# Two-layer graph kernel: neighbours' rows gathered beside the distance search, and a third sweep in plain fp32 that starts inside it

**Trace summary.** The page is one execution under the profiler, slowest core; times in us unless marked ns, Lnnn a source line. Parts: engine busy times, 40 slices in busy tenths (PEclk is TensorE's granted clock), DMA queues, the critical chain, the costliest instruction groups (busy, mean ns, idle before and its releaser), DMA issues.

```text
span 1045.5 us, 11309 instructions
## 1 busy us (share of the span) xinstructions
PE 913.2 (87%) x3315; PEld 611.6 (58%) x3315; DVE 810.2 (77%) x737; ACT 556.8 (53%) x609; POOL 302.7 (29%) x283
## 2 busy tenths in 40 slices
PE   6999999998899999998899999999987766865562
PEld 3444444445677777776666767767653544654452
DVE  7999999999788888848999889898892354654452
ACT  2100000004577777769888788787851454563551
POOL 2100000000120000000231321322314788887883
PEclk9999999999999999999999999999999896888886
DMA  9777777778788888850013534444348875776541
GB/s 333 274 293 282 278 284 277 287 282 330 284 337 333 333 333 335 321 182 0 1 30 71 100 77 83 91 80 90 78 100 206 310 273 185 262 260 228 170 174 46
DMA packets 51353, 216.80 MB, mean 207 GB/s; under 512 B 5888, under 2 KB 14976, under 8 KB 29824
## 3 DMA queue, kind: packets, MB, share of 16 engines
q1 hardware_dynamic: 41216, 203.44, 57.6%
q0 software_dynamic: 4736, 10.49, 3.1%
q10 hardware_dynamic: 5376, 2.56, 0.9%
HBM read 212.27 MB, written 4.19 MB: 207 GB/s over the span
## 4 chain that ended last, share of the span: by engine, by line
PE 35%; issue 28%; POOL 18%; DVE 10%; DVEq 4%; ACT 3%; DMA 1%; POOLq 1%; ACTq 0%; SPq 0%
PE psum L463 17%; POOL gathered L1095 17%; PE psum L361 6%; PE psum L487 6%; PE psum L365 4%; DVE a_lo L862 3%; DVE idx L923 2%; DVEq L922 2%; DVE top L921 2%; ACT a_hi L571 1%; DVEq L926 1%; DMA x_sb<-in_x 1%; PE psum L400 1%; ACT rows L618 1%; DMA scaled_features<-feat_now 0%
## 5 line engine op out<-in xcount | busy, mean ns | idle before, releaser
L862 DVE TENSOR_TENSOR a_lo<-ring,a_hi 128x2048 fp32r<-128x2048 f32 x104 | 237.3, 2290 | 144.0 <-ACT a_hi L571 144.0
L571 ACT ACTIVATE a_hi<-ring 128x2048 fp32r<-128x2048 f32 x104 | 198.7, 1918 | 106.5 <-PE psum L365 75.7
L343 PE MATMUL psum<-ring,feat_a 128*128 128x512 f32 x512 | 224.7, 597 | 0.0
L1095 POOL DMA_INDIRECT gathered<-scaled_features,idx_now x128 | 183.6, 1435 | 44.2 <-issue 37.6
L618 ACT ACTIVATE rows<-psum,sq_col 128x1024 f32<-128x1024 f32 x128 | 138.7, 1109 | 50.6 <-PE psum L463 45.9
L343 PEld LDWEIGHTS psum<-ring,feat_a 128*128 128x128 f32 x512 | 97.1, 192 | 116.9 <-issue 116.9
L921 DVE MAX8 top<-rows 128x8 f32<-128x4096 f32 x32 | 141.6, 4425 | 24.5 <-ACT rows L650 23.8
L923 DVE FIND_INDEX8 idx<-top,rows 128x8 uint32<-128x4096 f32 x32 | 141.4, 4419 | 0.3 <-issue 0.3
L361 PE MATMUL psum<-a_hi,feat_c_hi 128*128 128x512 f32 x160 | 75.4, 471 | 69.3 <-ACT a_hi L571 69.3
L766 DVE TENSOR_TENSOR acc<-acc,ring 128x2048 f32<-128x2048 f32 x56 | 128.7, 2298 | 5.7 <-issue 1.1
L650 ACT ACTIVATE rows<-rows 128x2048 f32<-128x2048 f32 x64 | 122.7, 1918 | 6.2 <-DVE z_norm L887 0.9
(11 more groups left out here) (105 smaller groups left out, 1036.6 us busy)
## 6 DMA issues: line engine op xcount, KB each, us to landing
ring<-in_at SPq DMA_DIRECT2D x168, 1024.0 KB, 4.9
ring<-in_at SPq DMA_DIRECT2D x28, 768.0 KB, 6.6
last_tiles<-in_at SPq DMA_DIRECT2D x4, 768.0 KB, 11.5
x_sb<-in_x SPq DMA_DIRECT2D x8, 256.0 KB, 8.8
scaled_features<-feat_now POOLq DMA_DIRECT2D x8, 256.0 KB, 3.7
gathered<-scaled_features,idx_now POOLq DMA_INDIRECT x128, 4.0
out<-out_sb ACTq DMA_DIRECT2D x8, 256.0 KB, 2.8
b_row<-in_b ACTq DMA_DIRECT2D x3, 64.0 KB, 7.5
```

Source lines behind the costliest of these rows:

```text
L343: last = nc.tensor.matmul(psum[:, bank, :], feat_a[:, t, :], ring[:, g % SLOTS, k, :], start=(t == 0), stop=(t == TILES - 1))
L571: nc.scalar.activation(a_parts[0][:, g % 2], ring[:, g % SLOTS], ACT.Copy).then_inc(hi_ready, 1)
L862: nc.vector.tensor_tensor(a_parts[1][:, g % 2], ring[:, g % SLOTS], a_parts[0][:, g % 2].bitcast(F32), ALU.subtract).then_inc(dve_groups, 1)
L1095: nc.gpsimd.indirect_dma_start(out=gathered[slot][:, m, :], out_offset=None, in_=u_d, in_offset=bass.IndirectOffsetOnAxis(ap=idx_now[:, sl ...
```

**Old kernel.**

| | before |
|---|---|
| device time, median of 3 | 1046.85 us (1043.7 to 1048.06) |
| the profiled execution: span | 1045.5 us |
| PE busy | 913.2 us (87%) |
| DVE busy | 810.2 us (77%) |
| ACT busy | 556.8 us (53%) |
| POOL busy | 302.7 us (29%) |
| distances brought to SBUF | 460.9 to 773.1 us (starts of first and last) |
| MAX8 searches | 473.1 to 776.4 us (starts of first and last) |
| indirect gathers | 804.2 to 1031.6 us (starts of first and last) |

**Reference program.**

```python
h = relu(layernorm(x))
Ap = alpha * A;  diag(Ap) += 1 - alpha
x = x + relu((Ap.sum(1)^-1)[:, None] * Ap @ h @ W.T + b)         # first sweep over A
h = relu(layernorm(x))
def lap(A, v):
    d = A.sum(1) ** -0.5
    return d[:, None] * (A @ (d[:, None] * v))
z = leaky_relu(lap(A, h) @ W1 + b1, 0.1)                         # second sweep over A
d2 = maximum(|z_i|^2 + |z_j|^2 - 2 z_i.z_j, 0)                   # 4096 x 4096
S = exp(-sqrt(d2 + 1e-10) / 2), kept only for the 4 nearest j of each i
out = x + lap(S + A, h) @ W2 + b2                                # third sweep over A
```

**Patch.** Constants and places: four chunks instead of three are done beside the distances, six tiles behind instead of two groups, each in its own bank and one matmul after each pair of distance matmuls. The other four chunks are plain fp32 too; nothing of the third sweep is split. ScalarE copies the distances' PSUM to SBUF as it stands (there is no scale, bias or negation; the search's result is converted after). The unscaled features `h` are stored in DRAM during the first sweep and the second's beginning; GpSimd gathers the neighbours' rows of a group as soon as its indices are known, 16 indirect transfers for a group. The neighbour's own d is missing from those rows, so it is looked up after the search: the index is cut into tile number and row in the tile, the rows are spread over partitions by a matmul with ones, compared with the partition's number (a one-hot matrix, `hot`), multiplied with the table of d (two fp32r parts, 64 columns), and VectorE picks the tile's column. Its product with the similarity weighs the gathered row. The sum of a node's neighbours is transposed and added into the chunk's own PSUM bank by the matmul with `ident`. These steps are placed in a list of turns, each turn being four plain fp32 matmuls of the sweep. All of TensorE's loops after the second sweep are written out. Of the diff, with most removed lines and the smaller helpers left out:

```diff
-EARLY = 3
-ROW_SLOTS = 3
+EARLY = 4
+LAG = 6
+TILE_SLOTS = 2
+LATE_SLOTS = 4
+HOT_SLOTS = 16
...
+        TURNS = [("early", t) for t in range(TILES - LAG, TILES - K)]
+        TURNS += [("late", n) for n in range(GROUPS - 1)]
+        TURNS += [("early", t) for t in range(TILES - K, TILES)]
+        TURNS += [("late", n) for n in range(GROUPS - 1, LATE)]
+        def d2_turn(r):
+            return 8 + min(r, 8) * 4 // 3 + max(r - 8, 0)
+        def rows_turn(r):
+            return 3 + r
+        def near_turn(c):
+            last = max(u for u, (what, n) in enumerate(TURNS) if (n // GROUPS + EARLY == c if what == "late" else c < EARLY))
+            return max(d2_turn(2 * c + 1) + 3, last + 1)
+        def weight_turn(c):
+            return near_turn(c) + 1
+        AFTER = max(near_turn(CHUNKS - 1) + 2, len(TURNS))
...
+            def load_tile(t):
+                if t >= TILE_SLOTS:
+                    sp.wait_ge(tile_used, t - TILE_SLOTS + 1)
+                sp.dma_start(tile_slots[:, t % TILE_SLOTS], at_tiles[t // K, t % K][:, 0:EARLY, :]).then_inc(tile_in[t % TILE_SLOTS], DMA)
+            def load_late(n):
+                if n == 0:
+                    sp.wait_ge(pair_ready, TILES * PAIRS)
+                if n >= LATE_SLOTS:
+                    sp.wait_ge(late_used, n - LATE_SLOTS + 1)
+                sp.dma_start(late_slots[:, n % LATE_SLOTS].rearrange("p k n -> p (k n)"),
+                             at_d[EARLY + n // GROUPS, n % GROUPS]).then_inc(late_in[n % LATE_SLOTS], DMA)
             sp.wait_ge(dve_groups, 2 * SWEEP)
...
+            for t in range(TILES - K):
+                load_tile(t)
+            for n in range(LATE_SLOTS):
+                load_late(n)
...
+            def pair(t, q):
+                pe.wait_ge(pair_free, t * PAIRS + (q + 1))
+                own = slice(t * P, (t + 1) * P)
+                parts = ((pick[:, :], z_norm), (z_hi[:, own], z_hi), (z_hi[:, own], z_lo), (z_lo[:, own], z_hi))
                 for m, (lhs, rhs) in enumerate(parts):
                     for b in range(2):
                         last = nc.tensor.matmul(psum[:, BANK_PAIRS + 2 * (q % 2) + b, :], lhs, cols(rhs, 2 * q + b),
                                                 start=(m == 0), stop=(m == len(parts) - 1))
                 last.then_inc(pair_ready, 1)
+            def early(t, c):
+                if c == 0:
+                    pe.wait_ge(u_ready, t // K + 1)
+                    pe.wait_ge(tile_in[t % TILE_SLOTS], (t // TILE_SLOTS + 1) * DMA)
+                m = nc.tensor.matmul(psum[:, BANKS3[c], :], h1[:, t, :], tile_slots[:, t % TILE_SLOTS, c, :],
+                                     start=(t == 0), stop=(t == TILES - 1), skip_group_check=True)
+                if c == EARLY - 1:
+                    m.then_inc(tile_used, 1)
+            def late(n, k):
+                c, g = EARLY + n // GROUPS, n % GROUPS
+                if k == 0:
+                    pe.wait_ge(late_in[n % LATE_SLOTS], (n // LATE_SLOTS + 1) * DMA)
+                    if n == 0:
+                        pe.wait_ge(pair_free, TILES * PAIRS + 2)
+                    if g == 0 and c >= 6:
+                        pe.wait_ge(out_ready, c - 5)
+                m = nc.tensor.matmul(psum[:, BANKS3[c], :], h1[:, g * K + k, :], late_slots[:, n % LATE_SLOTS, k, :],
+                                     start=(g == k == 0), stop=(g == GROUPS - 1 and k == K - 1), skip_group_check=True)
+                if k == K - 1:
+                    m.then_inc(late_used, 1)
+            def spread_rows(t):
+                if t < HOT_SLOTS:
+                    pe.wait_ge(spread_act, t + 1)
+                else:
+                    pe.wait_ge(spread_pool, t - HOT_SLOTS + 1)
+                if t == 0:
+                    pe.wait_ge(pair_free, TILES * PAIRS + 2)
+                else:
+                    pe.wait_ge(hot_ready, t)
+                nc.tensor.matmul(ps_rows, ones_r[:, :], spread[:, t % 2, :], start=True, stop=True).then_inc(rows_psum, 1)
+            def look_up(r):
+                pe.wait_ge(hot_ready, 2 * r + 2)
+                if r == 0:
+                    pe.wait_ge(d2_split, 1)
+                else:
+                    pe.wait_ge(d2_taken, r)
+                for a in range(2):
+                    for j in range(NEAR):
+                        last = nc.tensor.matmul(ps_d2[:, a, j, :], hot[:, (2 * r + a) % HOT_SLOTS, j * P:(j + 1) * P],
+                                                d2_parts[:, :, :].rearrange("p a t -> p (a t)"), start=True, stop=True)
+                last.then_inc(d2_psum, 1)
+            def add_near(c):
+                pe.wait_ge(near_ready, c + 1)
+                for k in range(K):
+                    last = nc.tensor.matmul(psum[:, BANKS3[c], k * P:(k + 1) * P], near_sum[:, k, :], ident[:, :],
+                                            start=False, stop=True, skip_group_check=True)
+                last.then_inc(near_psum, 1)
...
             pe.wait_ge(q_done, CHUNKS + 1)
...
-            stream_parts(2, EARLY, BANKS3[1], feat_c, a_parts3, last_early)
...
+            pair(0, 3)
+            for t in range(1, TILES):
+                for q in range(PAIRS):
+                    pair(t, q)
+                    if t >= LAG:
+                        early(t - LAG, q)
+            for u in range(AFTER):
+                for step in range(K):
+                    if u < len(TURNS):
+                        what, n = TURNS[u]
+                        if what == "early":
+                            early(n, step)
+                        else:
+                            late(n, step)
+                    for r in range(TWOS):
+                        if step == 0 and d2_turn(r) == u:
+                            look_up(r)
+                        if step == 1 and rows_turn(r) == u:
+                            spread_rows(2 * r)
+                        if step == 3 and rows_turn(r) == u:
+                            spread_rows(2 * r + 1)
+                    for c in range(CHUNKS):
+                        if step == 2 and near_turn(c) == u:
+                            add_near(c)
+                        if step == 2 and weight_turn(c) == u:
+                            weights3(c)
...
+            def row_pair(t, q):
+                act.wait_ge(pair_ready, t * PAIRS + (q + 1))
+                nc.scalar.activation(rows[:, t % 2, q * 2 * CHUNK:(q + 1) * 2 * CHUNK],
                                      psum[:, BANK_PAIRS + 2 * (q % 2):BANK_PAIRS + 2 * (q % 2) + 2, :].rearrange("p b n -> p (b n)"),
-                                     ACT.Relu, scale=-2.0, bias=tile_at(sq_col, i * K + k)).then_inc(pair_free, 1)
+                                     ACT.Copy).then_inc(pair_free, 1)
+            def similarities(i):
+                act.wait_ge(dist_ready, i + 1)
+                nc.scalar.activation(tiles(sim, i), dist[:, :, :], ACT.Exp, scale=-0.5).then_inc(sim_ready, 1)
...
+            for t in range(1, TILES):
+                act.wait_ge(row_free, t + 1)
+                for q in range(PAIRS):
+                    row_pair(t, q)
+                    if q == 1 and t >= LAG - 1 and t % K == 1:
+                        similarities(t // K - 1)
+            def spread_index(t):
+                act.wait_ge(near_parts, t // K + 1)
+                if t >= 2:
+                    act.wait_ge(rows_psum, t - 1)
                 for j in range(NEAR):
...
+                    last = nc.scalar.activation(spread[:, t % 2, j * P:(j + 1) * P], ident[:, :], ACT.Copy,
+                                                scale=near_at[:, 0, t, j:j + 1])
+                last.then_inc(spread_act, 1)
+            def scale_rows(r):
+                act.wait_ge(weight_ready, r + 1)
+                act.wait_ge(rows_in[2 * r // K], K * NEAR * DMA)
+                for t in range(2 * r, 2 * r + 2):
+                    for j in range(NEAR):
+                        row = gathered[t // K][:, t % K * NEAR + j, :]
+                        last = nc.scalar.activation(row, row, ACT.Copy, scale=weight[:, t, j:j + 1])
                 last.then_inc(rows_scaled, 1)
...
+            for t in range(2):
+                spread_index(t)
+            for u in range(AFTER + 1):
+                for r in range(TWOS):
+                    if rows_turn(r) == u and r + 1 < HOT_SLOTS // 2:
+                        for t in range(2 * r + 2, 2 * r + 4):
+                            spread_index(t)
+                        if r == 0:
+                            similarities(GROUPS - 1)
+                    if d2_turn(r) == u:
+                        scale_rows(r)
+                for c in range(CHUNKS):
+                    if near_turn(c) == u:
+                        keep(c)
+                    if weight_turn(c) + 1 == u:
+                        store_out(c)
...
+            def search(t):
+                dve.wait_ge(pair_free, (t + 1) * PAIRS + 2)
```

(174 more changed lines are left out.)

405 lines of the change are left out of this document (132 added, 273 removed).

**Effect.** Faster: a run takes 4.4% less time than it did.

The changed kernel takes 1000.57 us (median of 4 runs, 999.62 to 1002.76) beside 1046.26 us of the kernel before on the same chip: a ratio of 0.956, 95% interval 0.954 to 0.958. The profiled execution has a span of 1001.1 us.

What follows compares the result with a forecast made beforehand. TensorE was taken as the limit beside the distances and after them: pairs end near 799 us, plus 185 of TensorE work, 18 of stalls and start, and 10 of tail, give 1012 us, range 990 to 1040.

Steps and rivals of the forecast that it cites:

- two brakes, gathers and splitting: Old third sweep: TensorE busy 37 of 60 us at clock 0.80, held up by gathers (ScalarE waited 78.5 us) and splitting.
- The cost beside the distances: Distance stage: a fourth early matmul raises TensorE's tile from 9.96 to 10.84 us, some 28 us more, pairs ending near 799.
- 185 us of TensorE's work after the pairs: Last stage: 133 us of fp32 matmuls, 25 of look-ups, 8 of spreads, 19 of transposes and W2 products.
- 18 us of stalls: Last stage: VectorE's picks hold TensorE up about 1.5 us a turn where spreads and look-ups share turns, start included.
- 10 us of tail after the last matmul: End of the kernel: 10 us still to run once TensorE's last matmul is done.
- Full clock: Last stage: TensorE expected at full clock, as it was 1.00 when busy 34.4 of 40 us.
- The forecast way to slower: Last stage: stalling mixed turns keep the clock at 0.80, costing 46 us more, about 1058 us; chance of slower 0.09.

**Why the prediction held, and where its parts were off.**

The forecast was 1012 us in a range of 990 to 1040, a gain of 35 us. Measured were 1000.6 us beside 1046.3, a gain of 46.

**The main cause of the gain.** In the kernel before, GpSimd's 128 indirect gathers set the pace of the third sweep: they were issued one after the other from 804 to 1032 us, and the kernel ended 14 us later. A third of the 183.6 us that they took was not their own. A gather issued while VectorE subtracted one SBUF tile from another (the low part of A) was held until the subtraction ended: 40 gathers took 1.86 us or more instead of 0.95 (two of them held by an addition of gathered rows), 61 us in all. The change takes both away: nothing is subtracted, and the gathers lie beside the search, where they take 957 ns and nobody waits for them. From the last row's copy to the end it took 193 us instead of 272; the distance stage before it grew by 35 us.

With the subtraction's second operand read from PSUM and nothing else changed the kernel before took 991.1 us instead of 1048.3; with only the splitting undone it took 988.1. So the 46 us of the change are more than covered by that one part. The rest of the change (gathers moved, a fourth early chunk, look-ups) costs some 12 us on top of it (ratio 0.956 against 0.943). The look-ups, which only the move makes necessary, cost about 23 us (20 by the times as they stand), and without them the changed kernel would be at 0.934. The other order was not run: a kernel with the gathers moved and the splitting kept would show what the move is worth by itself. With three of four gathers left out and the splitting kept the kernel before took 967.4 us, so the third sweep is freed too when most gathers leave it; what they cost in another place is not in that number. What is shown is that undoing the splitting is enough and that the move did not pay on top of it.

**The old third sweep as held up by two brakes, gathers and splitting.** The direction was right, the reading was not. The forecast took the gathers' 183.6 us as their own time and did not ask why the same instruction took 1435 ns in the mean. The two brakes were mostly one: the splitting hurt by lengthening the gathers. With the splitting work kept and only the holding removed (the operand in PSUM) the kernel was within 3 us of the one without any splitting.

**The cost beside the distances, 10.84 us a tile and 28 us in all.** The tile was right: four quarters of 2.71 us. The sum was not: 26 x 10.84 - 24 x 9.96 - 2 x 9.0 (two tiles more have early matmuls and leave VectorE's pace of 9.0 us) is 25 us, not 28, so by its own terms the pairs would have ended near 796 us and not 799. They ended near 808.7, and the stage cost 35 us more than before. The missing step was the wait for the scaled features: 9.9 us over the stage, 6.4 of them before the first early matmul. The quarter after that took 4.7 us (521.7 to 526.4) instead of 2.7, at a granted clock of 0.64 from 522 to 527 us. With the early matmuls eight tiles behind the distances instead of six these waits were gone and the stage was 16 us shorter, 7 of them matmuls that had only moved.

**185 us of TensorE's work after the pairs.** It was about 172: 152 fp32 matmuls at 0.86 us, 131; eight look-ups took 1.21 us, so 128 took 19.4 instead of 25; a spread 0.23, 7.3 in all instead of 8; four short fp32 matmuls 0.89, so the 64 took 14.3 instead of 19.

**18 us of stalls, mostly where VectorE's picks hold TensorE up.** The size was nearly right (15.6 us) and the place was not: 11.1 us were waits for loads of A, 9.5 of them for early tiles that follow each other through two slots. 1.3 us were for the one-hot matrices and 2.5 for the sums of the neighbours' rows; no wait of TensorE for the picks themselves shows.

**10 us of tail after the last matmul.** Some 5 beyond the short matmuls counted above. The end of the pairs was 10 us late, and work, stalls and tail together were 20 us less than forecast. These errors have opposite signs, so that 1000.6 came as near to 1012 as it did is in part luck.

**Full clock.** Right in the main: 0.986 over the span, and behind the first row of distances never under 0.89 in a window of 20 us or more, and that where TensorE waited. The forecast way to slower, mixed turns that stall enough for a clock of 0.80, did not happen in the changed kernel.

**What to carry to other kernels.**

When an instruction that other engines wait for takes twice its shortest time in one stage, lay its records beside those of the engine that may hold it before costing a redesign: here one operand moved to PSUM gave 57 us, more than the redesign's 46. That kernel serves only to show the cause, as its low part of A is not the low part; undoing the splitting alone keeps the result and gave 60. Price what a move makes necessary (some 23 us of look-ups) against the part that pays by itself. A wait removed in one stage is only won if the next stage can take the work sooner.

**What the runs showed of the hardware.**

A GpSimd indirect gather, which reads its indices from SBUF, was held when it was issued during a VectorE instruction with two SBUF operands, and ended 0.81 to 0.84 us after it: 38 gathers by a subtraction of 2.29 us and two by an addition of 1.22 us in the kernel before, four by the addition with the subtraction's operand in PSUM. With one operand in PSUM the same subtraction (2284 ns) held none of the 75 short gathers issued during it. MAX8 and FIND_INDEX8, with one long SBUF operand, held none in the changed kernel either: 88 gathers were issued during one, and the longest of all 128 took 1.07 us. The Trainium skill, SBUF — State Buffer, section "Who interferes with whom", states that a VectorE instruction with two SBUF inputs contends with a GpSimd instruction that reads SBUF; these runs agree, with 61 us. A switch from fp32r to fp32 matmuls and back in each quarter of a tile cost TensorE nothing that can be seen. Two fp32r matmuls of 512 columns took 0.46 us where no fp32 one lay between them (501 to 507 us), and one fp32 matmul 0.86 us in a row of 20 (950.66 to 967.83 us); 4 x 0.46 + 0.86 = 2.70 us, and a quarter took 2.71.
